# Loading by halves, new places for the work on input tiles, and residual tiles loaded by GpSimd, in a fused attention and feed-forward kernel on eight cores

**Profiler page.** How to read it: one execution, slowest core, us unless ns; L and a number is a source line. 1 busy time by engine, 2 the same in 40 slices (tenths; PEclk the granted TensorE clock), 3 DMA queues, 4 the chain that set the end, 5 groups by cost and what they waited for, 6 DMA issues and landing times.

```text
span 2633.6 us, 36471 instructions; the slowest of 8 cores (2615.9 to 2633.6 us)
## 1 busy us (share of the span) xinstructions
PE 2533.1 (96%) x12139; PEld 1190.3 (45%) x12384; DVE 1917.8 (73%) x2212; ACT 1171.1 (44%) x1301; POOL 116.1 (4%) x212
## 2 busy tenths in 40 slices
PE   5789999999999999999999999999999999999998
PEld 3344444444444444444444444444444444444443
DVE  5666666665675777777777777778899888875555
ACT  4654444433345544444455444434445444432221
POOL 1000000000000000000000000000000000000000
PEclk9989999999999999999999999999999999999999
DMA  9405555145674444444444444567656766676999
GB/s 217 138 2 98 104 98 97 23 160 184 204 210 131 89 80 84 93 81 80 94 77 91 84 81 88 114 188 213 190 146 186 215 185 176 196 212 198 340 326 329
DMA packets 162278, 388.46 MB, mean 148 GB/s; under 512 B 35120, under 2 KB 109232, under 8 KB 144048
## 3 DMA queue, kind: packets, MB, share of 16 engines
q1 hardware_dynamic: 130096, 264.47, 30.6%
q0 software_dynamic: 32000, 121.65, 26.0%
HBM read 377.69 MB, written 94.37 MB: 179 GB/s over the span
## 4 chain that ended last, share of the span: by engine, by line
PE 66%; DMA 14%; DVE 9%; issue 4%; ACT 4%; SPq 3%; DVEq 0%; POOL 0%; ACTq 0%; another core or an unknown queue 0%; POOLq 0%
PE pall L553 33%; PE pall L477 15%; PE pall L583 14%; DMA regM<-h_scr 4%; DVE regM L859 3%; DMA regM<-x_scr 2%; SPq L1208 2%; DMA regA<-x_scr 2%; DVE gs L711 2%; DMA out<-regA 1%; PE pall L532 1%; DMA regM<-x_in 1%; DMA regB<-x_in 1%; ACT regM L1047 1%; PE pall L440 1%
## 5 line engine op out<-in xcount | busy, mean ns | idle before, releaser
L553 PE MATMUL pall<-regB,regM 128*128 128x512 bf16 x4011 | 890.7, 380 | 4.5
L553 PEld LDWEIGHTS pall<-regB,regM 128*128 128x128 bf16 x4096 | 401.2, 98 | 470.4 <-issue 2.3
L477 PE MATMUL pall<-regA,regM 128*128 128x512 bf16 x1993 | 477.5, 384 | 11.1 <-ACT regA L936 8.7
L711 DVE TENSOR_REDUCE gs<-regM 128x128 f32<-128x2048 bf16 (+1 forms) x128 | 466.4, 3644 | 0.1
L583 PE MATMUL pall<-regA,regM 128*128 128x512 bf16 x2008 | 442.3, 379 | 8.6 <-DMA regM<-h_scr 6.4
L1065 ACT ACTIVATE regM<-pall 128x512 bf16<-128x512 f32 x256 | 152.6, 597 | 434.6 <-PE pall L553 431.5
L583 PE MATMUL pall<-regB,regM 128*128 128x512 bf16 x1506 | 332.1, 379 | 5.7 <-DMA regM<-h_scr 4.2
L583 PEld LDWEIGHTS pall<-regA,regM 128*128 128x128 bf16 x2048 | 199.9, 98 | 247.9 <-issue 9.7
L477 PEld LDWEIGHTS pall<-regA,regM 128*128 128x128 bf16 x2048 | 197.2, 99 | 226.6 <-issue 17.2
L1011 ACT ACTIVATE regM<-regM 128x2048 bf16<-128x2048 bf16 x128 | 244.2, 1908 | 69.0 <-DVE regB L751 27.6
L823 DVE TENSOR_TENSOR regM<-regM 128x512 bf16<-128x512 bf16 x256 | 107.9, 422 | 197.2 <-ACT regM L1065 196.8
(11 more groups left out here) (103 smaller groups left out, 1807.9 us busy)
## 6 DMA issues: line engine op xcount, KB each, us to landing
regM<-h_scr SPq DMA_DIRECT2D x49, 2048.0 KB, 9.6
regM<-wfc POOLq DMA_DIRECT2D x64, 512.0 KB, 5.9
regM<-wproj POOLq DMA_DIRECT2D x64, 512.0 KB, 6.4
h_scr<-regM SPq DMA_DIRECT2D x31, 1024.0 KB, 5.1
regB<-x_in SPq DMA_DIRECT2D x16, 1024.0 KB, 14.0
regM<-x_in SPq DMA_DIRECT2D x16, 1024.0 KB, 9.7
x_scr<-regM SPq DMA_DIRECT2D x16, 1024.0 KB, 8.0
regA<-h_scr SPq DMA_DIRECT2D x8, 2048.0 KB, 23.2
```

The source lines that it names most:

```text
L477: h = pe.matmul(bank(tt), wf[p % 2][:, k, tt * P:(tt + 1) * P], x1T[:, g, k, :], start=(k == 0), stop=(k == 15))
L553: h = pe.matmul(bank((n + 4) % 6), tern[m % 3][:, k, :], x3T[:, k, g * T:(g + 1) * T], start=(k == 0), stop=(k == 15))
L711: ve.tensor_reduce(gs[i % 2][:, 0:w], traw[i % 3].rearrange("p (j n) -> p n j", n=w), axis=AX.X, op=ALU.add, apply_absolute_value=True).th ...
```

**Old kernel.**

- time, median of 3: 2629.45 us (2627.06 to 2636.59)
- the profiled execution's own time: 2635.16 us
- its span, slowest core: 2633.6 us
- spans of the 8 cores: 2615.9 to 2633.6 us
- granted clock of TensorE, mean of each core: 0.989 to 0.994
- TensorE busy: 2533.1 us (96%)
- VectorE busy: 1917.8 us (73%)
- ScalarE busy: 1171.1 us (44%)
- GpSimd busy: 116.1 us (4%)
- TensorE busy, tenths in the first 4 of 40 slices: 5, 7, 8, 9
- DMA busy, tenths in the first 4 of 40 slices: 9, 4, 0, 5

**Reference program.**

```python
def _L0_attn_ref(x, W_q, W_kv, W_o):
    B, S, D = x.shape
    H = NUM_HEADS      # 16, hd = 128
    hd = D // H
    q = (x @ W_q.T).reshape(B, S, H, hd)
    kv = (x @ W_kv.T).reshape(B, S, H, hd)
    qf = _l2_normalize_complex(jnp.fft.fft(q, axis=-1))
    kvf = _l2_normalize_complex(jnp.fft.fft(kv, axis=-1))
    kvf = jnp.cumsum(kvf, axis=1)
    values_hat = jnp.fft.ifft(qf * kvf, axis=-1).real.astype(x.dtype)
    return values_hat.reshape(B, S, D) @ W_o.T

def _L0_ffn_ref(x, W_fc, W_proj):
    w1 = _ternary_weight(W_fc, GROUP)      # GROUP = 64
    h = jnp.einsum('bsd,hd->bsh', x, w1)   # 8192 hidden
    h = jnp.square(jax.nn.relu(h))
    hn = _rms_norm(h)
    w2 = _ternary_weight(W_proj, GROUP)
    return jnp.einsum('bsh,dh->bsd', hn, w2)

x = x + _layernorm(_L0_attn_ref(_layernorm(x, axis=-1), L0_attn_W_q, L0_attn_W_kv, L0_attn_W_o), axis=-1)
x = x + _layernorm(_L0_ffn_ref(_layernorm(x, axis=-1), L0_ffn_W_fc, L0_ffn_W_proj), axis=-1)
```

**Modification.**

- The first two x tiles are loaded by two halves of 1024 columns each, and VectorE sums the first half when it is there. VectorE and ScalarE no longer both wait for the constants ahead of the sums. x tile 5 waits for the weight of raw buffer 1's second load.
- One table (TURN) held the place of a tile's turn; its sums were two places ahead and its norm one. Now three tables hold the places of sums (STATS), norm (MAKE) and turn (TURN). Tiles 6 and 7 get their norm from VectorE, as tiles 0 to 3 do.
- The order of the jobs ahead of step 0 and in steps 0 and 1 is new, and the copies out of PSUM are shared out anew between ScalarE and VectorE.
- ScalarE runs one Ln before the first x tile's.
- h2 tiles are loaded by two halves of 32 of the 64 blocks. The first half waits for the first half of the matmuls, and of the squares, that read the buffer before; the matmuls wait for each half on its own.
- The residual tiles 2 to 15 of stage two are issued by GpSimd, not by SyncE, in its order ahead of some of the ternary weights' loads.

New semaphores and the first and last h2 loads' halves are left out of the diff, and one wait of ScalarE and VectorE for each fold's copy in place of one in the first fold alone.

```diff
--- before.py
+++ after.py
@@ -32,7 +32,15 @@
 LAST = {p: max(s for s, (q, _) in enumerate(STEPS) if q == p) for p in range(8)}
 
 
-TURN = [-1, -1, -1, -1, 3, 5, 6, 7, 8, 10, 12, 14, 16, 18, 20, 22]
+
+STATS = {4: 3, 5: 5, 6: 6, 7: 7, 8: 8, 9: 8, 10: 12, 11: 12, 12: 16, 13: 16, 14: 20, 15: 20}
+MAKE = {4: 4, 5: 6, 6: 7, 7: 7, 8: 9, 9: 10, 10: 13, 11: 14, 12: 17, 13: 18, 14: 21, 15: 22}
+TURN = {4: 5, 5: 7, 6: 7, 7: 7, 8: 10, 9: 11, 10: 14, 11: 15, 12: 18, 13: 19, 14: 22, 15: 23}
+BY_DVE = (0, 1, 2, 3, 6, 7)
+
+
+def tiles_at(table, z):
+    return [t for t in sorted(table) if table[t] == z]
 
 
 def aux_jobs():
@@ -40,16 +48,22 @@
 
     mid = {z: [] for z in range(-1, 4 * NS)}
     end = {z: [] for z in range(-1, 4 * NS)}
-    for t, c in ((0, 0), (1, 1), (2, 2), (3, None)):
-        end[-1] += [("t", t, 0), ("t", t, 1)]
-        if c is not None:
-            end[-1] += [("w", c, j) for j in range(4)]
-    for z, c in ((0, 3), (1, 4), (2, 5), (3, 6), (4, 7), (28, 8), (29, 9), (30, 10), (31, 11)):
+    for kind, c in (("t", 0), ("t", 1), ("t", 2), ("w", 0), ("t", 3), ("w", 1)):
+        end[-1] += [(kind, c, j) for j in range(2 if kind == "t" else 4)]
+    for z, c in ((0, 2), (1, 3), (28, 8), (29, 9), (30, 10), (31, 11)):
         mid[z] += [("w", c, 0), ("w", c, 1)]
         end[z] += [("w", c, 2), ("w", c, 3)]
+    end[2] += [("w", 4, 0), ("w", 4, 1)]
+    mid[3] += [("w", 4, 2), ("w", 4, 3)]
+    mid[3] += [("w", 5, 0), ("w", 5, 1)]
+    end[3] += [("w", 5, 2), ("w", 5, 3)]
+    end[4] += [("w", 6, 0), ("w", 6, 1)]
+    mid[5] += [("w", 6, 2), ("w", 6, 3)]
+    end[5] += [("w", 7, j) for j in range(4)]
     for t in range(4, NT):
-        mid[TURN[t]].append(("t", t, 0))
-        end[TURN[t]].append(("t", t, 1))
+        late = t in (6, 7)
+        (end if late else mid)[TURN[t]].append(("t", t, 0))
+        (mid if t == 5 else end)[TURN[t]].append(("t", t, 1))
     for p in range(2, 7):
         for j in range(4):
             s = 8 + 4 * (p - 2) + j
@@ -67,7 +81,11 @@
 
 def on_act(job):
     kind, c, j = job
-    return kind == "t" or (kind == "w" and c < 2) or (kind == "w" and j % 2 == 0) or (kind == "o" and j % 2 == 1)
+    if kind == "t":
+        return (c, j) not in ((3, 1), (7, 1))
+    if kind == "w":
+        return j < 3 if c == 0 else j < 2 if c < 12 else j % 2 == 0
+    return j % 2 == 1
 
 
 def evac_count(a, act):
...
@@ -468,6 +488,7 @@
                     if tt == 0:
                         a = FILL_NO[("t", 4 * g + 3, 1)]
                         pe.wait_ge(s_auxA, evac_count(a, True))
+                        pe.wait_ge(s_auxD, evac_count(a, False))
                         folded(4 * p + 1)
                     if tt == 2:
                         folded(4 * p + 3)
@@ -576,33 +597,41 @@
                         pe.wait_ge(s_fc, v - 5)
                     else:
                         pe.wait_ge(s_f3, v - 53)
-                pe.wait_ge(s_hl[HB[v]], DMA * HN[v])
                 for m in range(NM):
+                    if m % 32 == 0:
+                        pe.wait_ge(s_hl[HB[v]][m // 32], DMA * HN[v])
                     if v == 0 and m == 60:
                         pe.wait_ge(s_hb, DMA)
                     h = pe.matmul(bank(fbank(v)), h2t[HB[v]][:, m, :], wp[q % 2][:, m, :],
                                   start=(m == 0), stop=(m == NM - 1))
+                    if m == 31:
+                        h.then_inc(s_pm, 1)
                 h.then_inc(s_pf, 1)
                 if rms_due(v) is not None:
                     rms_sum(rms_due(v))
 
         def vector_program(ve):
             def stats_x(t):
-                ve.wait_ge(s_x[t % NX], DMA * (t // NX + 1))
+                if t < 2:
+                    ve.wait_ge(s_xh[t], DMA)
+                else:
+                    ve.wait_ge(s_x[t % NX], DMA * (t // NX + 1))
                 for i in range(4):
+                    if t < 2 and i == 2:
+                        ve.wait_ge(s_x[t], DMA)
                     ve.bn_stats(st_x[:, 6 * i:6 * i + 6], xin[t % NX][:, i * T:(i + 1) * T]).then_inc(s_bn, 1)
                 ve.wait_ge(s_bn, 4 * (t + 1))
-                if 2 <= t < 6:
+                if t >= 2:
                     ve.wait_ge(s_srs, t - 1)
-                    ve.wait_ge(s_x1, t - 1)
-                elif t >= 6:
-                    ve.wait_ge(s_snm, t - 5)
+                    if t - 2 in BY_DVE:
+                        ve.wait_ge(s_x1, t - 1)
+                    else:
+                        ve.wait_ge(s_snm, sum(u not in BY_DVE for u in range(t - 1)))
                 ve.bn_aggr(mv_x[t % 2], st_x).then_inc(s_mv, 1)
                 ve.wait_ge(s_mv, t + 1)
                 ve.tensor_scalar(nm_x[t % 2], mv_x[t % 2][:, 0:1], -1.0, None, op0=ALU.mult).then_inc(s_st, 1)
 
-            def x1_first(t):
-
+            def x1_dve(t):
                 ve.wait_ge(s_srs, t + 1)
                 if t >= 2:
                     ve.wait_ge(s_aux, FILL_NO[("t", t - 2, 1)] + 1)
@@ -618,11 +647,14 @@
                 ve.wait_ge(s_aux, a + 1)
                 if kind == "w":
                     p, i = divmod(c, 4)
-                    if j == 1 and p >= 2:
+                    if p >= 2:
                         ve.wait_ge(s_mm, 4 * (LAST[p - 2] + 1))
                     dst = wf[p % 2][:, 4 * j:4 * j + 4, :].rearrange("p k (m r h e) -> p k m r h e", m=2, r=2, h=2)
                     src = bank(b).rearrange("p (k r e) -> p k r e", k=4, r=2)
                     ve.tensor_copy(dst[:, :, i // 2, :, i % 2, :], src).then_inc(s_auxD, 1)
+                elif kind == "t":
+                    g, tl = divmod(c, 4)
+                    ve.tensor_copy(x1T[:, g, 8 * j:8 * j + 8, tl * P:(tl + 1) * P], turn_view(b, j)).then_inc(s_auxD, 1)
                 else:
                     o = 4 * c + j
                     if o >= 4:
@@ -676,20 +708,20 @@
                 h.then_inc(s_val, 1)
 
             ve.memset(carry[:, :], 0.0).then_inc(s_car, 1)
-            ve.wait_ge(s_const, 2 * DMA)
             for t in range(4):
                 stats_x(t)
-                if t:
-                    x1_first(t - 1)
-            x1_first(3)
+                x1_dve(t)
+            ve.wait_ge(s_const, 2 * DMA)
             for job in JOBS[-1]:
                 aux_evac(job)
             for s in range(NS):
                 for tt in range(4):
                     z = 4 * s + tt
-                    for t in range(4, NT):
-                        if TURN[t] - 2 == z:
-                            stats_x(t)
+                    for t in tiles_at(STATS, z):
+                        stats_x(t)
+                    for t in tiles_at(MAKE, z):
+                        if t in BY_DVE:
+                            x1_dve(t)
                     for job in MID[z]:
                         aux_evac(job)
                     if tt == 1:
@@ -778,7 +810,10 @@
                     ve.wait_ge(s_yl, t)
                 ve.bn_aggr(mv_y, st_y[t % 2]).then_inc(s_ym, 1)
                 ve.wait_ge(s_yr, t + 1)
-                ve.wait_ge(s_xr[t % 2], DMA * (t // 2 + 1))
+                if t < 2:
+                    ve.wait_ge(s_xr[t], DMA)
+                else:
+                    ve.wait_ge(s_xg[t % 2], DMA * (t // 2))
                 if t == 0:
                     ve.wait_ge(s_nq, NS)
                     ve.wait_ge(s_rq, NS)
@@ -919,7 +954,7 @@
                 x1_root(t)
                 se.wait_ge(s_srs, t + 1)
                 se.activation(nr_x, nm_x[t % 2], AF.Copy, scale=rs_x[t % 2]).then_inc(s_snm, 1)
-                se.wait_ge(s_snm, t - 3)
+                se.wait_ge(s_snm, sum(u not in BY_DVE for u in range(t + 1)))
                 if t >= 2:
                     se.wait_ge(s_aux, FILL_NO[("t", t - 2, 1)] + 1)
                 se.activation(x1b[t % 2], xin[t % NX], AF.Identity, bias=nr_x, scale=rs_x[t % 2]).then_inc(s_x1, 1)
...
@@ -967,17 +1002,23 @@
                 se.activation(rq, lnf, AF.Exp, scale=-0.5).then_inc(s_rq, 1)
 
             se.wait_ge(s_const, 2 * DMA)
+            se.activation(ln_x, eps_ln, AF.Ln).then_inc(s_warm, 1)
+            se.wait_ge(s_warm, 1)
             x1_root(0)
             x1_root(1)
             for job in JOBS[-1]:
                 aux_evac(job)
-                if job in (("t", 0, 1), ("t", 1, 1)):
-                    x1_root(job[1] + 2)
+                if job == ("t", 0, 1):
+                    x1_root(2)
+                elif job == ("t", 2, 1):
+                    x1_root(3)
             for s in range(NS):
                 for tt in range(4):
                     z = 4 * s + tt
-                    for t in range(4, NT):
-                        if TURN[t] - 1 == z:
+                    for t in tiles_at(MAKE, z):
+                        if t in BY_DVE:
+                            x1_root(t)
+                        else:
                             x1_make(t)
                     for job in MID[z]:
                         aux_evac(job)
@@ -1079,8 +1120,9 @@
                 if rms_slot(v) is not None:
```

(70 more changed lines are left out.)

**Effect.** About level: a run takes 0.23% less time than it did.

The changed kernel takes 0.9977 of the time of the kernel before (95% interval 0.9967 to 0.9988), some 6 us less; the medians of all 20 runs of each are 2629.58 and 2635.85 us. Forecast were 2599 us and a gain of 30 us. Runs and cores that the chip slowed down for a while are left out of the ratios, and where a profile holds such cores, the text names them.

What follows compares the result with a forecast made beforehand. TensorE, busy 96% of the span, was taken as the bound, with about 100 us idle to win. Gains of 13, 11, 4 and 9 us sum to 37, less 7 for moved stalls: 2599 us, range 2583 to 2617.

Steps and rivals of the forecast that it cites:

- the projection's waits: Stage one: 13 us from the first 90 us and 11 us from the steps that follow.
- a sum of 37: Whole kernel: gains of 13, 11, 4 and 9 us, before 7 us are taken off.
- The steps behind, forecast 11 us: Projection after the first 90 us: sums ahead of the products and norm a bank before the turn win 11 us.
- the waits of 14.0 us: Projection's later steps: TensorE's 4 waits for tiles summed only after the products and then normed by ScalarE in 2.10 us.
- The first 90 us, forecast 13 us: Projection's start: later sums of tile 4 and x tile 5 held back win half of two waits, some copy stalls: 13 us.
- the 18.7 us ahead of the first turn: First 90 us: TensorE's wait for the first x1 tiles, half of it counted as gain.
- 8.7 us for turned tiles: First 90 us: TensorE's wait, taken as one, for ScalarE's copies of turned tiles; half counted as gain.
- The last stage, forecast 9 us: Last stage: 11 waits for h2 tiles cost 10.6 us; loading first halves half a tile earlier wins 9 us.
- The output projection, forecast 4 us: Stage two: TensorE waits 5.8 us for banks behind late residual tiles; issue by GpSimd, free of SyncE's transposes, wins 4 us.
- The 7 us taken off: Whole kernel: 7 us deducted for stalls moving to the next limit, such as twice as many transfers and more TensorE waits.
- The way to the other side that was named: Saturated transfers at the start, residual loads delaying weights and halves fetching less well return all gain: 2632 us; no own chance.

**Why the prediction was wrong.**

The forecast was 2599 us, with 2617 as its upper end, from 2629.45 us before; the change gave 0.9977 of the time before, some 6 us in place of 30, and its median is 2629.58 us against 2635.85. The bound of the kernel was named rightly (TensorE's idle time is all there is to win), and most of the waits that the change acts on. What failed is the step from a wait that the diff takes aim at to time at the end of the stage: 24 us were put down for the projection's waits, and its end did not move. (A step of the projection is four banks of 16 matmuls each; the places in the table are counted in banks.)

**The main cause: stage one kept its length, because its waits only changed their place.** 24 us of a sum of 37 were to come from it, 13 in the first 90 us and 11 in the steps behind. The projection ended at 579.4 us after and 578.8 before. Built alone, the stage-one part left it at 578.5 us on the four cores that kept their clock.

- *The steps behind, forecast 11 us, measured 2.9 (85.9 to 83.0 us).* The forecast took it that sums ahead of VectorE's products, and a norm a bank ahead of the turn, remove the waits of 14.0 us. The norm was a bank ahead of the turn before, too. New in the table are later turns, by one or two banks, and for the first tile of each pair later sums; both sums of a pair now stand at the start of a step, behind the scan and the squares of the step before. ScalarE waited 3.40 us for them, TensorE 2.65 us for the tile; and the last tile of a group was turned in the bank right ahead of the step that reads it, which cost another 2.7 and 3.5 us, where before it had been two banks ahead. With only the first sums of each pair moved back to the banks that the kernel before had for them, behind the products, the same stretch took 75.9 us and the projection ended 7.7 us sooner. So sums behind the products were not the fault: with the turn two banks behind them TensorE waited 4.2 to 4.4 us (one core before the change), with the turn four banks behind them these waits were gone. With the sums, norms and turns of the last two tiles of both groups one or two banks sooner than in the change the projection ended at 566.8 to 570.8 us on the undisturbed cores, 9 to 11 us sooner. So the engines had the room, most of the 11 us were there to be had, and the order in the table missed them. The forecast had not followed each engine's order around the new places.
- *The first 90 us, forecast 13 us, measured a loss of 2.2 (bank 8 at 86.4 and 88.6 us).* The forecast took half of the 18.7 us ahead of the first turn and half of 8.7 us for turned tiles, which it read as one wait and which were two, the longest 6.5. The first turn came 3.3 us sooner, but bank 0 needs four tiles, and the norm of the fourth started at 28.09 us after and 28.32 before: halves of the first two tiles don't reach it. Bank 0 won 1.7 us. Steps 0 and 1 then took 3.9 us more, with one more weight tile to fold and copy in them. With the sums of tiles 5 to 7 a bank sooner, bank 7 became 2.5 us shorter but banks 4 and 5 became 1.8 us longer, where TensorE had a new wait of 3.0 us for VectorE's copies of folded weights, and bank 8 began only 1.4 us sooner. Here no single wait sets the time; what does is not settled beyond that.

**The last stage, forecast 9 us, measured 4.2 in the median.** The mechanism was right, the term was too large: with the halves alone the stage took 887.1 us on each of eight cores, from 887.2 to 898.4. The size was read off one core. The profile shows the slowest core, and its 10.6 us of waits for h2 tiles were the most of all; the others had 0 to 4.9 us. That core's stage became 11.3 us shorter, but another core is then the slowest, and the chip's time falls by less.

**The output projection, forecast 4 us, measured 3.3, in part by luck.** The size came out, the mechanism only in part. The wait that was to go, TensorE's for banks behind VectorE, was 5.9 us before and 5.5 after (medians of eight cores), since VectorE's wait for late residual tiles (17.6 us) gave way to one of 14.8 us for the stores of x2, which still follow SyncE's rows of transposes. That the stage is shorter holds in more than one profile: its median was 239.6 us over 22 undisturbed cores of the three kernels with SyncE's loads and 235.7 over the 32 cores of the four with GpSimd's. Which waits that took away was not tried alone.

**The 7 us taken off** for stalls that move to the next limit should have been some 30. The way to the other side that was named (loads and transfers in each other's way) did not show: there was no wait for weights behind the residual tiles in stage two of the slowest core, and no loss from twice as many h2 loads, as their stage is as long as the shortest of before.

A wait also costs more than itself. Before the change, on core 1, these eight matmuls came after a wait:

```profile
86.38 3.57 PE L477 MATMUL pall<-regA,regM 128*128 128x512 bf16 x8 [6.19 <-ACT regA L936]
```

and eight of the same size behind no wait, on core 1 after the change:

```profile
64.14 1.89 PE L498 MATMUL pall<-regA,regM 128*128 128x512 bf16 x8
```

The granted clock was 0.50 from 86 to 90 us and 1.00 from 64 to 66: those behind the wait ran at 1.2 GHz in place of 2.4, and start 427 ns apart in place of 216. The Trainium skill, "TensorE: Matmul & The Clock Gate", Part 1, "Wait — 56ns, not 53.3ns?", gives 426.7 ns from start to start of 512-column matmuls at the lower and 215.7 at the higher level, and the trace agrees. From 86 to 172 us the granted clock of core 1 was 0.89 before and 0.94 after. On that core each of the three waits of 4.2 to 4.4 us before the change was followed by matmuls at the lower level (0.50 at 112, 134 and 157 us); of the four waits of 2.65 to 3.52 us after it, those at bank 14 and bank 24 were and those at bank 16 and bank 22 were not. That fits a stretch which kept its idle time (13.3 us before and 13.4 after, bank 8 to 24, medians of six cores) and still became 2.9 us shorter.

**What to carry to other kernels.**

A table that says when small jobs run is priced by walking through each engine's order around the new place: what stands right ahead of the job there, and who reads its product first. A job that feeds another engine belongs in a gap of its engine, with room ahead of its reader: here sums four banks ahead of the turn cost no wait, and sums two banks ahead, in the same gap, cost more than 4 us each time. Moving three of twelve sums by two banks was worth 7.7 us at the end of the projection, where the whole table was worth nothing. And a wait read off the slowest core is to be looked up on the other cores before it enters a sum, since the next slowest core sets the end.

**What the runs showed of the hardware.**

In four of the seven profiles pairs of cores ran for a while at a granted clock of 0.81. With only the stage-one part of the change, and with the turns of tiles 10, 11, 14 and 15 a bank sooner, it was four cores each, from 93 or 94 to 254 us; with the h2 halves alone it was cores 6 and 7, from 754 to 916 us; with the sums of tiles 5 to 7 sooner, cores 2 and 3 from 38 to 374 us and cores 0 and 1 from 2452 us on. TensorE on core 0 of the first was busy throughout (us, busy time, matmuls in it, granted clock, DMA share, GB/s):

```profile
200.00:220.00 20.00, 20.00 (x114) 0.81 0.52 86
...
280.00:300.00 20.00, 20.00 (x110) 1.00 0.47 83
```

In the first two kernels these cores ended the projection 12 to 19 us later than the others, more than any edit of the table won. From bank 8 to bank 24 the slowed cores of the first lost little: they took 85 us where two undisturbed ones took 84, as TensorE's idle time there was 5 to 6 us and not 14 to 15. The kernel with the h2 halves alone has stage one as it was before the change, so the new order of stage one is not needed for it. What brings it on is not shown.
